# Edge stage of a graph layer: spherical factors of all edges loaded once, radial inputs loaded for seven steps at a time, and loops of fourteen steps on TensorE and ScalarE

## The chip, the cores and the metric

The kernel runs on one core of one Trainium2 chip. The metric is the device time of one execution in microseconds (us); lower is better. The kernel before the change was run three times: 1538.64, 1548.85 and 1547.23 us, median 1547.23 us. One further execution was recorded by the profiler; every row shown below is from that one.

## The reference

A layer norm of 3125 nodes with 256 features feeds a graph layer over 50,000 edges, whose result is added to the input; a feed-forward layer with one shared and eight routed experts (two per node) follows. The change touches the graph layer's work on edges:

```python
hid = silu(edge_length_embedded @ fc_w0 / sqrt(8))       # 8 radial inputs per edge
w = hid @ fc_w1 / sqrt(64)                               # wA, wB, wC, wD, 64 each
xs0, xs1 = h0[edge_src], h1[edge_src]                    # gathered node rows
sh0, sh1 = edge_attr[:, :1], edge_attr[:, 1:4]           # 4 spherical factors per edge
midA = wA * xs0 * sh0
midD = wD * einsum('euc,ec->eu', xs1, sh1) / sqrt(3)
midB = (wB * xs0)[:, :, None] * sh1[:, None, :]
midC = wC[:, :, None] * xs1 * sh0[:, None, :]
y0, y1 = segment_sum(mid0, edge_dst), segment_sum(mid1, edge_dst)
```

Edges come sorted by destination. All of it is 32-bit floating point.

## The kernel before

The program has five parts, one after the other with barriers between: a node stage (layer norm, the table `h_tab` of rows to gather, keys of the destinations), the edge stage, an update of the nodes, the shared expert with the writing of routing slots, and the routed experts. The change is in the edge stage (`edge_block`), with one load added to the node stage (`node_block`).

The edge stage has T = 98 steps of 512 edges (128 partitions by C = 4 columns). In a step:

- SyncE (SP, L506 to L517) loads two halves of the step's radial inputs, `e_st`, 8 partitions of 1 KB each (L513), as soon as TensorE's `hid_done` says that the step two before has used the buffer; then the step's spherical factors `sh_st`, 128 partitions of 64 bytes (L517), as soon as ScalarE's `hots_done` says the same of that buffer. These are the only waits in SP's loop, and it takes them strictly in this order.
- GpSimd (POOL, L538) gathers the source rows: four indirect DMAs of 128 rows into one of seven ring buffers, as soon as VectorE's products of seven steps before (`prod_done`) have left that buffer. Four ring buffers lie in a big weight tile, three are tiles of their own.
- TensorE (PE) computes the hidden radial layer (`hidden`, L681, a wait on `e_in`, the arrival of `e_st`), the radial weights (`radial`, L690, four matmuls), and the segment sum (`segment`, L702 and L706, four times one and three matmuls). Its loop body handles step t + 2 in `hidden`, t + 1 in `radial` and t in `segment`.
- ScalarE (ACT) applies the silu (L552) and multiplies the one-hot matrix `hot` by each of the four spherical factors of each column (`scale_hot`, L563): 16 activations of 128x64, each with a per-partition scale from `sh_st`.
- VectorE (DVE) adds a finished segment sum to the accumulator (`add_y`, L621, two instructions), builds the one-hot matrix of a later step (`one_hot`, L594), and forms the products of radial weights and gathered rows (`products`, L606, L608, L610).

Semaphores alone set the order between engines: `segment` waits for `hots_done`, `y_done` and `prod_done`; `add_y` waits for `seg_done`; `one_hot` of step j + 2 waits for `hots_done` of step j; POOL's gathers of step t wait for the products of step t - 7. TensorE and ScalarE have loops of two steps (48 turns and two steps outside), VectorE has a loop of fourteen steps, POOL's 98 steps are written out.

Of the kernel before, what the change touches and what calls it, by code (L numbers as in the profile page):

```python
# [14 lines left out]
P = 128  # L15
# [40 lines left out]
def at(i, n=1):  # L56
    return bass.ds(i, n)


def gnn_moe_kernel(nc, x, src_t, dst_t, dst_w, sh_t, ele_t, z_t, w_sc0, w_sc1, w_l0, w_l1, fc0, fc1, w_20, w_21,  # L60
# [11 lines left out]
    with ExitStack() as whole:  # L72
# [24 lines left out]
        with ExitStack() as graph:  # L97
            def gkeep(name, shape, dt=F32):
                return graph.enter_context(nc.sbuf_tensor(name, shape, dt))

            s_sb = gkeep("s_sb", [P, NT, FEAT])
            y_sb = gkeep("y_sb", [P, BLOCKS + 2, FEAT])
            zo = gkeep("zo", [P, NT])
            with ExitStack() as edges:
                def ekeep(name, shape, dt=F32):
                    return edges.enter_context(nc.sbuf_tensor(name, shape, dt))

                rounds_i = ekeep("rounds_i", [1, 1], I32)
# [26 lines left out]
def node_block(nc, v):  # L135
# [7 lines left out]
    src_sb, dst_all, w0, fc_w = v["src_sb"], v["dst_all"], v["w0"], v["fc_w"]  # L143
    assert NG % 2 == 1

    with ExitStack() as ctx:
# [42 lines left out]
        fc_in = sem("fc_in")  # L189
# [17 lines left out]
        def _(sp):  # L207
# [23 lines left out]
            for g in range(1, NG):  # L231
# [205 lines left out]
def edge_block(nc, v):  # L437

    src_sb, dst_all, w0, fc_w = v["src_sb"], v["dst_all"], v["w0"], v["fc_w"]
# [3 lines left out]
    h_tab, ele_t, sh_t, slots_d, out = v["h_tab"], v["ele_t"], v["sh_t"], v["slots_d"], v["out"]  # L443
# [7 lines left out]
    with ExitStack() as ctx:  # L451
# [6 lines left out]
        def sem(name):  # L458
# [12 lines left out]
        rows = [v["wlo0"][:, C * FEAT * i:C * FEAT * (i + 1)].bitcast(F32).rearrange("p (c a u) -> p c a u", c=C, a=4)  # L471
                for i in range(LENT)]
        rows += [sb(f"rows{i}", [P, C, 4, MUL])[:] for i in range(RING - LENT)]
# [13 lines left out]
        sh_in = [sem(f"sh_in{i}") for i in range(2)]  # L487
# [11 lines left out]
        def _(sp):  # L499
# [5 lines left out]
            with sp.Fori(0, R) as r:  # L505
                with sp.Fori(0, T // 2) as k:  # L506
                    for p in range(2):
                        t = k * 2 + p
                        first_edge = sp.snap(t * STEP)

                        sp.wait_ge(hid_done, r * T + t + 1)
                        for half in range(2):
                            sp.dma_start(e_st[p][NB * half:NB * (half + 1), :],  # L513
                                         ele_t[:, at(first_edge + PART * half, PART)]).then_inc(e_in[p], 16)
                        first_sh = sp.snap(t * (4 * C))
                        sp.wait_ge(hots_done, r * T + t + 1)
                        sp.dma_start(sh_st[p][:], sh_t[:, at(first_sh, 4 * C)]).then_inc(sh_in[p], 16)  # L517
# [26 lines left out]
        def _(act):  # L544
# [10 lines left out]
            def scale_hot(r, k, j, p):  # L555

                act.wait_ge(sh_in[p], 16 * (r * (T // 2) + k + 1))
# [13 lines left out]
            with act.Fori(0, R) as r:  # L571
                silu(r, 0, 0)
                silu(r, 1, 1)
                scale_hot(r, 0, 0, 0)
# [5 lines left out]
                scale_hot(r, T // 2 - 1, T - 1, 1)  # L580
# [90 lines left out]
        def _(pe):  # L671
# [5 lines left out]
            def hidden(r, k, j, p):  # L677

                pe.wait_ge(e_in[p], 32 * (r * (T // 2) + k + 1))
                pe.wait_ge(silu_done, r * T + j + 1)  # L680
                nc.tensor.matmul(psE[p][:, 0:PART], w0[:], e_st[p][:], start=True, stop=True  # L681
# [29 lines left out]
            with pe.Fori(0, R) as r:  # L711
                hidden(r, 0, 0, 0)
                hidden(r, 0, 1, 1)
# [1225 lines left out]
```

## Time and profile before

| what | value |
|---|---|
| runs | 1538.64, 1548.85, 1547.23 us, median 1547.23 us |
| the profiled execution's own time | 1540.11 us |
| its span, first to last instruction | 1538.3 us |
| node stage | from 0 to about 59 us |
| edge stage | from about 59 to 833 us |
| update of the nodes | from 833 to about 960 us |
| shared expert and routing slots | from about 960 to 1035 us |
| routed experts | to 1538 us |

Half of the span is the edge stage. The profile is read in this order: a table by stretches shows which engines are busy in which part; the waits of one engine show what ended its idle time ("remote" stands where the awaited instruction had ended long before by the profile's account, and "issue" where nothing was awaited that the profile shows); the timeline of one engine shows single instructions with the idle time ahead of them in brackets. Idle time of an engine that is not on the path to the end costs nothing.

### The profile page before, as it was taken

To read this page: it belongs to the slowest core of one execution; us is meant where nothing else is said; L and a number is where in the kernel's file an instruction comes from. 1 tells how busy PE (TensorE), PEld (TensorE's weight loads), DVE (VectorE), ACT (ScalarE), POOL (GpSimd) and SP (SyncE) were. 2 spreads that over 40 slices of the span, in tenths; PEclk is the share of its full clock that TensorE was granted. 3 is DMA by queue.
4 is the path that set the end of the run, shared out by engine and by line. 5 is a ranking of instruction groups with operands and counts; after the bars stand their busy time and mean duration, and the time that the engine had idled before them with its cause. 6 is when DMAs were issued, how large, how long until landed. Compare 5 with 4: busy or idle time off the path is not lost. (4 is left out here: it accounts for less than half of the span.)

```text
span 1538.3 us, 30513 instructions
## 1 busy us (share of the span) xinstructions
PE 1225.2 (80%) x8929; PEld 1024.3 (67%) x8929; DVE 765.4 (50%) x1842; ACT 721.9 (47%) x2353; POOL 615.8 (40%) x645
## 2 busy tenths in 40 slices
PE   4628788778787878877887889529979999999994
PEld 3416566556565655555666659429979999999994
DVE  6514354454543534444455777104436666666652
ACT  4615465556554645555566555205624344444331
POOL 3354444545554454554540000760013444444443
PEclk9758877988878887898889989759989999999997
DMA  4322222222222222222223455103222443433322
GB/s 145 103 84 69 75 59 74 78 65 82 67 76 72 61 76 63 71 75 67 77 67 96 169 191 160 47 10 97 73 93 61 92 92 76 95 93 70 69 42 31
DMA packets 91907, 125.53 MB, mean 82 GB/s; under 512 B 29278, under 2 KB 70670, under 8 KB 91712
## 3 DMA queue, kind: packets, MB, share of 16 engines
q0 software_dynamic: 31792, 67.29, 17.9%
q1 hardware_dynamic: 56128, 54.01, 11.3%
q10 hardware_dynamic: 3920, 3.41, 0.6%
q8 instruction: 33, 0.54, 0.1%
q14 instruction: 34, 0.28, 0.1%
HBM read 98.30 MB, written 26.36 MB: 81 GB/s over the span
## 5 line engine op out<-in xcount | busy, mean ns | idle before, releaser
L706 PE MATMUL psY<-prod,hots 128*64 128x128 f32 x2352 | 383.3, 318 | 92.3 <-issue 91.1
L706 PEld LDWEIGHTS psY<-prod,hots 128*64 128x64 f32 x2352 | 320.8, 162 | 126.0 <-issue 125.3
L563 ACT ACTIVATE hots<-hot,sh_st 128x64 f32<-128x64 f32 x1568 | 385.4, 334 | 4.6 <-issue 4.4
L702 PE MATMUL psY<-prod,hots 128*64 128x256 f32 x784 | 282.3, 475 | 38.5 <-issue 24.2
L538 POOL DMA_INDIRECT x_wlo<-h_tab,src_sb x224 | 214.0, 955 | 201.4 <-DVE prod L610 136.1
L621 DVE SCALAR_TENSOR_TENSOR y_sb<-psY,mask,y_sb 128x256 f32 x196 | 85.6, 478 | 354.3 <-remote 331.2
L538 POOL DMA_INDIRECT rows<-h_tab,src_sb x168 | 160.6, 956 | 167.7 <-DVE prod L610 119.0
L1718 ACT ACTIVATE q_hf<-q_psA,x_b 128x256 f32<-128x256 f32 x232 | 109.0, 474 | 217.8 <-PE q_psA L1277 206.8
L552 ACT ACTIVATE hid<-psE 128x256 f32<-128x256 f32 x98 | 36.9, 377 | 351.8 <-remote 285.5
L1669 POOL DMA_INDIRECT out_rows<-q_ob,q_index x58 | 98.5, 1698 | 184.5 <-DVE q_ob L1781 169.2
L702 PEld LDWEIGHTS psY<-prod,hots 128*64 128x64 f32 x784 | 97.2, 158 | 96.0 <-issue 83.1
L1846 PE MATMUL q_psB<-x_whi,q_hhi 128*128 128x256 f32 x464 | 135.7, 293 | 22.6 <-DVE x_wlo L1806 22.5
L690 PE MATMUL psW<-fc_w,hid 64*128 64x256 f32 x784 | 137.7, 462 | 17.2 <-issue 16.8
L1762 DVE CAST q_hhi<-q_hf 128x256 fp32r<-128x256 f32 x232 | 71.2, 311 | 138.8 <-ACT q_hf L1718 125.3
L1277 PE MATMUL q_psA<-q_xhi,x_whi 128*128 x464 | 134.1, 289 | 1.7 <-DVE q_xlo L1756 1.7
L1277 PE MATMUL q_psA<-q_xlo,x_whi 128*128 x464 | 134.0, 289 | 0.0
L1277 PE MATMUL q_psA<-q_xhi,x_wlo 128*128 x464 | 133.2, 287 | 0.0
L1846 PE MATMUL q_psB<-x_wlo,q_hhi 128*128 128x256 f32 x464 | 132.7, 286 | 0.0
L1846 PE MATMUL q_psB<-x_whi,q_hlo 128*128 128x256 f32 x464 | 132.1, 285 | 0.0
L690 PEld LDWEIGHTS psW<-fc_w,hid 64*128 64x128 f32 x784 | 80.5, 216 | 67.1 <-issue 47.9
L1846 PEld LDWEIGHTS q_psB<-x_whi,q_hhi 128*128 128x128 f32 x464 | 89.7, 193 | 24.3 <-issue 24.0
L681 PE MATMUL psE<-e_st,w 16*128 16x256 f32 x196 | 80.8, 495 | 22.5 <-DMA e_st<-in_ele_t 15.3
(212 smaller groups left out, 2339.4 us busy)
## 6 DMA issues: line engine op xcount, KB each, us to landing
x_raw<-in_w SPq DMA_DIRECT2D x18, 1024.0 KB, 6.1
x_wlo<-h_tab,src_sb POOLq DMA_INDIRECT x224
x_sb<-in_x SPq DMA_DIRECT2D x5, 640.0 KB, 5.5
h_tab<-x_sb ACTq DMA_DIRECT2D x5, 640.0 KB, 3.2
u_x<-in_x SPq DMA_DIRECT2D x5, 640.0 KB, 7.4
xnew_d<-u_x SPq DMA_DIRECT2D x5, 640.0 KB, 3.4
xn_d<-u_xn SPq DMA_DIRECT2D x5, 640.0 KB, 4.9
s_xnew<-xnew_d SPq DMA_DIRECT2D x5, 640.0 KB
```

Of the source, the lines that this page charges most:

```text
L538: pool.indirect_dma_start(out=rows[t % RING][:, c, :, :].rearrange("p a u -> p (a u)"), out_offset=None, in_=h_tab, in_offset=bass.Indirec ...
L563: ins = nc.scalar.activation(hots[p][:, c, n, :], hot[p][:, c, :], ACT.Copy, scale=sh_st[p][:, 4 * c + n:4 * c + n + 1])
L621: ins = nc.vector.scalar_tensor_tensor(out=acc, in0=psY[p][:, 0:FEAT], scalar=mask[:, half, at(j)], in1=acc, op0=ALU.mult, op1=ALU.add)
L681: nc.tensor.matmul(psE[p][:, 0:PART], w0[:], e_st[p][:], start=True, stop=True).then_inc(hid_done, 1)
L690: ins = nc.tensor.matmul(psW[p][:, c, :, :], hid[p][part, P * (c % 2):P * (c % 2) + P], fc_w[part, :, :], start=True, stop=True)
L702: nc.tensor.matmul(psY[p][0:SPAN, 0:FEAT], hots[p][:, c, 0, :], prod[p][:, c, 0:4, :].rearrange("p a u -> p (a u)"), start=(c == 0), stop= ...
L706: ins = nc.tensor.matmul(side[:, k::3 - k, :][:, 0:2, :], hots[p][:, c, k + 1, :], prod[p][:, c, 4::k + 1, :][:, 0:2, :], start=(c == 0 an ...
L1277: ins = nc.tensor.matmul(ps, w1_part(w, k, f), x(k), start=(n == 0), stop=(n == len(terms) - 1))
L1669: pool.indirect_dma_start(out=out, out_offset=bass.IndirectOffsetOnAxis(ap=index[m][:], axis=0), in_=ob[m][:], in_offset=None, compute_op= ...
L1718: nc.scalar.activation(hf[f][:], psA[f % 4][:, 0:TOK], ACT.Gelu, bias=b1_sb[:, e + 1, f:f + 1]).then_inc(gelu_done, 1)
L1762: nc.vector.tensor_copy(hhi[:, f, :], hf[f][:]).then_inc(hhi_done, 1)
L1846: ins = nc.tensor.matmul(psB[:, at(side), m, :].rearrange("p o f -> p (o f)"), a[:, f, P * m:P * m + P], w2_part(w, f), start=(f == 0 and ...
```

## The change

The spherical factors of all edges (`sh_all`, 128 partitions of 6,272 bytes) are loaded once by SP at the end of the node stage; `scale_hot` takes its scale from there, at a place that depends on the step's number. The radial inputs come for seven steps in one pair of DMAs, into two alternating buffers, and are waited for once in seven steps. TensorE and ScalarE get loops of fourteen steps (six turns, and fourteen steps outside). The ring's last three gather buffers move into a second big weight tile.

```diff
+                sh_all = ekeep("sh_all", [P, T, C, 4])
 ...
+            sp.dma_start(sh_all[:].rearrange("p t c n -> p (t c n)"), v["sh_t"]).then_inc(sh_in, 16)
             sp.wait_ge(fc_in, 16 * 6)
             sp.wait_ge(tab_in, 32)
+            sp.wait_ge(sh_in, 16)
 ...
-        e_st = [sb(f"e_st{i}", [2 * NB, PART]) for i in range(2)]
-        sh_st = [sb(f"sh_st{i}", [P, 4 * C]) for i in range(2)]
+        e_st = [sb(f"e_st{i}", [2 * NB, RING, PART]) for i in range(2)]
 ...
-        rows += [sb(f"rows{i}", [P, C, 4, MUL])[:] for i in range(RING - LENT)]
+        rows = [v[("wlo0", "whi0")[i // LENT]][:, C * FEAT * (i % LENT):C * FEAT * (i % LENT + 1)].bitcast(F32)
+                .rearrange("p (c a u) -> p c a u", c=C, a=4) for i in range(RING)]
 ...
-                with sp.Fori(0, T // 2) as k:
+                with sp.Fori(0, T // TURN) as k:
                     for p in range(2):
-                        t = k * 2 + p
-                        first_edge = sp.snap(t * STEP)
-
-                        sp.wait_ge(hid_done, r * T + t + 1)
+                        first_edge = sp.snap((k * 2 + p) * (RING * STEP))
+
+                        sp.wait_ge(hid_done, r * T + (k * 2 + p) * RING + 2)
                         for half in range(2):
-                            sp.dma_start(e_st[p][NB * half:NB * (half + 1), :],
-                                         ele_t[:, at(first_edge + PART * half, PART)]).then_inc(e_in[p], 16)
-                        first_sh = sp.snap(t * (4 * C))
-                        sp.wait_ge(hots_done, r * T + t + 1)
-                        sp.dma_start(sh_st[p][:], sh_t[:, at(first_sh, 4 * C)]).then_inc(sh_in[p], 16)
+                            sp.dma_start(e_st[p][NB * half:NB * (half + 1), :, :],
+                                         ele_t[:, at(first_edge, RING * STEP)].rearrange(
+                                             "b (t h e) -> b t h e", t=RING, h=2)[:, :, half, :]).then_inc(e_in[p], 16)
 ...
-            def scale_hot(r, k, j, p):
-
-                act.wait_ge(sh_in[p], 16 * (r * (T // 2) + k + 1))
+            def scale_hot(r, j, p):
+
 ...
-                                                   scale=sh_st[p][:, 4 * c + n:4 * c + n + 1])
+                                                   scale=sh_all[:, at(j), c, n:n + 1].rearrange("p o n -> p (o n)"))
 ...
-                with act.Fori(0, T // 2 - 1) as k:
-                    silu(r, k * 2 + 2, 0)
-                    scale_hot(r, k, k * 2 + 1, 1)
-                    silu(r, k * 2 + 3, 1)
-                    scale_hot(r, k + 1, k * 2 + 2, 0)
+                with act.Fori(0, T // TURN - 1) as k:
+                    for q in range(TURN):
+                        turn_of(r, k, q)
+                for q in range(TURN - 2):
+                    turn_of(r, T // TURN - 1, q)
 ...
-            def hidden(r, k, j, p):
-
-                pe.wait_ge(e_in[p], 32 * (r * (T // 2) + k + 1))
+            def hidden(r, k, q):
+
+                j, p, part = k * TURN + q, q % 2, q // RING
+                if q % RING == 0:
+                    pe.wait_ge(e_in[part], 32 * (r * (T // TURN) + k + 1))
 ...
-                with pe.Fori(0, T // 2 - 1) as k:
-                    for p in range(2):
-                        t = k * 2 + p
-                        hidden(r, k + 1, t + 2, p)
-                        radial(r, t + 1, 1 - p)
-                        segment(r, t, p)
+                with pe.Fori(0, T // TURN - 1) as k:
+                    for q in range(TURN):
+                        turn_of(r, k, q)
+                for q in range(TURN - 2):
+                    turn_of(r, T // TURN - 1, q)
```

What the two engines that the change rewrites most then have to issue is shown by their instructions in program order. First ScalarE's loop before, from the silu of one step (L552) to the jump back (L575): a row ending in x16 stands for sixteen instructions in a row, and ISA and REGISTER_ALU are instructions on registers.

```order
L551 REGISTER_ALU
L552 ACTIVATE hid<-psE 128x256
L557 ISA
L558 ISA
L563 ACTIVATE hots<-hot,sh_st 128x64 x16
L549 ISA
L551 REGISTER_ALU
L552 ACTIVATE hid<-psE 128x256
L557 ISA
L563 ACTIVATE hots<-hot,sh_st 128x64 x16
L575 REGISTER_ALU
L575 COMPARE_AND_BRANCH
```

The same place in the changed kernel, the beginning of ScalarE's loop, with the silu now at L549 and the scaled one-hot at L559:

```order
L548 REGISTER_ALU
L549 ACTIVATE hid<-psE 128x256
L554 ISA
L559 ISA
L559 ACTIVATE hots<-hot,sh_all 128x64
L559 ISA
L559 ACTIVATE hots<-hot,sh_all 128x64
L559 ISA
L559 ACTIVATE hots<-hot,sh_all 128x64
L559 ISA
L559 ACTIVATE hots<-hot,sh_all 128x64
```

Each of the sixteen activations of a step now has one register instruction ahead of it, which works out the place of its scale; the waits for `sh_st` are gone, and the loop grows from 12 such rows to 492.

SP's loop before (two steps per turn), up to the second step's wait for `hots_done`, the last row:

```order
L513 ISA
L513 DMA e_st<-in_ele_t 8x256
L513 ISA
L513 DMA e_st<-in_ele_t 8x256
L517 ISA
L517 DMA sh_st<-in_sh_t 128x16
L511 ISA
L513 ISA
L513 DMA e_st<-in_ele_t 8x256
L513 ISA
L513 DMA e_st<-in_ele_t 8x256
L517 ISA
```

And SP's whole loop in the changed kernel (fourteen steps per turn):

```order
L512 ISA
L512 DMA e_st<-in_ele_t 8x7x256
L512 ISA
L512 DMA e_st<-in_ele_t 8x7x256
L510 ISA
L512 ISA
L512 DMA e_st<-in_ele_t 8x7x256
L512 ISA
L512 DMA e_st<-in_ele_t 8x7x256
L506 REGISTER_ALU
L506 COMPARE_AND_BRANCH
```

Three DMAs per step become four per fourteen steps, 294 in all become 28 and one in the node stage.

## Rows read from the trace of the kernel before

**Rows 1.** Stretches: each engine's busy us (instructions), granted clock, DMA share, GB/s.
```profile
370.00:500.00 130.00, 103.57 (x702) 74.80 (x703) 59.88 (x101) 68.25 (x277) 65.19 (x68) 0.84 0.26 73
...
800.00:833.00 33.00, 31.30 (x311) 25.88 (x307) 25.58 (x43) 28.11 (x115) 1.96 (x3) 1.00 0.27 79
```

**Rows 2.** Costliest groups: busy us, mean ns, idle before and its releaser.
```profile
L563 ACT ACTIVATE hots<-hot,sh_st 128x64 f32<-128x64 f32 x1568 | 385.4, 334 | 4.6 <-issue 4.4
...
L621 DVE SCALAR_TENSOR_TENSOR y_sb<-psY,mask,y_sb 128x256 f32 x196 | 85.6, 478 | 354.3 <-remote 331.2
...
L681 PE MATMUL psE<-e_st,w 16*128 16x256 f32 x196 | 80.8, 495 | 22.5 <-DMA e_st<-in_ele_t 15.3
```

**Rows 3.** POOL's timeline, gathers: start, duration, operation [idle before, releaser].
```profile
116.33 0.94 POOL L538 DMA_INDIRECT x_wlo<-h_tab,src_sb  x1 [10.47 <-DVE prod L610]
...
387.62 1.13 POOL L538 DMA_INDIRECT x_wlo<-h_tab,src_sb  x1 [4.93 <-DVE prod L610]
...
402.38 0.94 POOL L538 DMA_INDIRECT rows<-h_tab,src_sb  x1 [4.88 <-DVE prod L610]
...
411.29 0.95 POOL L538 DMA_INDIRECT rows<-h_tab,src_sb  x1 [0.30 <-issue]
...
418.26 1.18 POOL L538 DMA_INDIRECT rows<-h_tab,src_sb  x1 [6.03 <-DVE prod L610]
...
791.68 1.13 POOL L538 DMA_INDIRECT rows<-h_tab,src_sb  x1 [4.83 <-DVE prod L610]
```

**Rows 4.** DVE's timeline: the add after each burst, and one one-hot.
```profile
111.99 0.88 DVE L621 SCALAR_TENSOR_TENSOR y_sb<-psY,mask,y_sb 128x256 f32 x2 [23.87 <-remote]
...
397.84 0.88 DVE L621 SCALAR_TENSOR_TENSOR y_sb<-psY,mask,y_sb 128x256 f32 x2 [6.39 <-remote]
...
403.48 0.43 DVE L594 TENSOR_TENSOR hot<-iota_row,key 128x256 f32<-128x256 f32 x1 [1.13 <-ACT hots L563]
...
413.92 0.88 DVE L621 SCALAR_TENSOR_TENSOR y_sb<-psY,mask,y_sb 128x256 f32 x2 [7.68 <-remote]
```

**Rows 5.** PE's timeline inside one burst.
```profile
410.83 0.38 PE L702 MATMUL psY<-prod,hots 128*64 128x256 f32 x1 [0.99 <-issue]
```

**Rows 6.** The later stretch of scatters: by stretch, by line L1401, PE's timeline.
```profile
1005.00:1010.00 5.00, 0.00 (x0) 0.00 (x0) 0.00 (x0) 0.00 (x0) 3.78 (x5) 0.50 0.03 3
...
L1401 POOL DMA_INDIRECT slots_d<-meta_i,pos_i x50: 965/969/2008, 961.2 to 1025.6; - x50
...
1031.81 0.37 PE L1284 MATMUL s_psB<-x_whi,s_hhi 128*128 128x256 f32 x1 [1.03 <-issue]
```

**Rows 7.** SP's timeline: the last pair of radial loads in two bursts.
```profile
392.50 1.04 SPq L513 DMA_DIRECT2D e_st<-in_ele_t  x2
...
409.35 1.44 SPq L513 DMA_DIRECT2D e_st<-in_ele_t  x2
```

**Rows 8.** ACT's timeline: sixteen scaled one-hots, and two activations of the node stage.
```profile
403.50 3.92 ACT L563 ACTIVATE hots<-hot,sh_st 128x64 f32<-128x64 f32 x16
...
28.64 0.47 ACT L361 ACTIVATE x_sb<-node_psH,zi 128x256 f32 x1
29.00 0.48 ACT L363 ACTIVATE s_sb<-node_psH,zs 128x256 f32 x1
```

**Rows 9.** DMA issues: tile, count, KB each, us to landing; SP's timeline.
```profile
x_sb<-in_x SPq DMA_DIRECT2D x5, 640.0 KB, 5.5
...
u_wr<-in_w_r SPq DMA_DIRECT2D x1, 8.0 KB, 1.8
...
21.93 0.34 SPq L235 DMA_DIRECT2D span_all<-span_d  x1
```

**Rows 10.** DMA queues of instruction loads from 145 to 850 us: packets, MB, share.
```profile
q14 instruction: 8, 0.07, 0.0%
q8 instruction: 2, 0.03, 0.0%
```

**Rows 11.** SP's waits: us in total, times, longest.
```profile
SPq L522 <- DMA x_raw<-in_w: 7.5, 1, 7.5
```

More of the change, by code:

```diff
@@ L142, in node_block @@
     block_f, mask, residue = v["block_f"], v["mask"], v["residue"]
-    src_sb, dst_all, w0, fc_w = v["src_sb"], v["dst_all"], v["w0"], v["fc_w"]
+    src_sb, dst_all, w0, fc_w, sh_all = v["src_sb"], v["dst_all"], v["w0"], v["fc_w"], v["sh_all"]
     assert NG % 2 == 1
@@ L188, in node_block @@
         z_in, w_in, dst_in, tab_in = sem("z_in"), sem("nw_in"), sem("dst_in"), sem("tab_in")
-        fc_in = sem("fc_in")
+        fc_in, sh_in = sem("fc_in"), sem("sh_in")
         x_in = [sem(f"x_in{g}") for g in range(NG)]
@@ L437, in edge_block @@
 def edge_block(nc, v):
-    src_sb, dst_all, w0, fc_w = v["src_sb"], v["dst_all"], v["w0"], v["fc_w"]
+    src_sb, dst_all, w0, fc_w, sh_all = v["src_sb"], v["dst_all"], v["w0"], v["fc_w"], v["sh_all"]
     raw, w_in, iota_row = v["raw"], v["w_in"], v["iota_row"]
@@ L442, in edge_block @@
     block_f, mask, residue = v["block_f"], v["mask"], v["residue"]
-    h_tab, ele_t, sh_t, slots_d, out = v["h_tab"], v["ele_t"], v["sh_t"], v["slots_d"], v["out"]
+    h_tab, ele_t, slots_d, out = v["h_tab"], v["ele_t"], v["slots_d"], v["out"]
     PART = STEP // 2
@@ L466, in edge_block @@
         low_row = sb("low_row", [1, T], I32)
-        e_st = [sb(f"e_st{i}", [2 * NB, PART]) for i in range(2)]
-        sh_st = [sb(f"sh_st{i}", [P, 4 * C]) for i in range(2)]
+        e_st = [sb(f"e_st{i}", [2 * NB, RING, PART]) for i in range(2)]
         hid = [sb(f"hid{i}", [P, PART]) for i in range(2)]
         LENT = WW // (C * FEAT)
-        rows = [v["wlo0"][:, C * FEAT * i:C * FEAT * (i + 1)].bitcast(F32).rearrange("p (c a u) -> p c a u", c=C, a=4)
-                for i in range(LENT)]
-        rows += [sb(f"rows{i}", [P, C, 4, MUL])[:] for i in range(RING - LENT)]
+        rows = [v[("wlo0", "whi0")[i // LENT]][:, C * FEAT * (i % LENT):C * FEAT * (i % LENT + 1)].bitcast(F32)
+                .rearrange("p (c a u) -> p c a u", c=C, a=4) for i in range(RING)]
         prod = [sb(f"prod{i}", [P, C, 8, MUL]) for i in range(2)]
@@ L486, in edge_block @@
         e_in = [sem(f"ee_in{i}") for i in range(2)]
-        sh_in = [sem(f"sh_in{i}") for i in range(2)]
         row_in = [sem(f"row_in{i}") for i in range(RING)]
@@ L573, in _, with turn_of @@
                 silu(r, 1, 1)
-                scale_hot(r, 0, 0, 0)
-                with act.Fori(0, T // 2 - 1) as k:
-                    silu(r, k * 2 + 2, 0)
-                    scale_hot(r, k, k * 2 + 1, 1)
-                    silu(r, k * 2 + 3, 1)
-                    scale_hot(r, k + 1, k * 2 + 2, 0)
-                scale_hot(r, T // 2 - 1, T - 1, 1)
+                scale_hot(r, 0, 0)
+                def turn_of(r, k, q):
+                    silu(r, k * TURN + q + 2, q % 2)
+                    scale_hot(r, k * TURN + q + 1, (q + 1) % 2)
+                with act.Fori(0, T // TURN - 1) as k:
[3 more added lines that the diff above has]
+                    turn_of(r, T // TURN - 1, q)
+                scale_hot(r, T - 1, 1)
         @block.vector
@@ L675, in _ @@
             pe.sem_inc(seg_done, 2)
-            def hidden(r, k, j, p):
-                pe.wait_ge(e_in[p], 32 * (r * (T // 2) + k + 1))
+            def hidden(r, k, q):
+                j, p, part = k * TURN + q, q % 2, q // RING
+                if q % RING == 0:
+                    pe.wait_ge(e_in[part], 32 * (r * (T // TURN) + k + 1))
                 pe.wait_ge(silu_done, r * T + j + 1)
-                nc.tensor.matmul(psE[p][:, 0:PART], w0[:], e_st[p][:], start=True, stop=True
+                nc.tensor.matmul(psE[p][:, 0:PART], w0[:], e_st[part][:, q % RING, :], start=True, stop=True
                                  ).then_inc(hid_done, 1)
@@ L711, in _, with turn_of @@
             with pe.Fori(0, R) as r:
-                hidden(r, 0, 0, 0)
-                hidden(r, 0, 1, 1)
+                hidden(r, 0, 0)
+                hidden(r, 0, 1)
                 radial(r, 0, 0)
-                with pe.Fori(0, T // 2 - 1) as k:
-                    for p in range(2):
-                        t = k * 2 + p
-                        hidden(r, k + 1, t + 2, p)
-                        radial(r, t + 1, 1 - p)
-                        segment(r, t, p)
+                def turn_of(r, k, q):
+                    j = k * TURN + q
+                    hidden(r, k + (q + 2) // TURN, (q + 2) % TURN)
+                    radial(r, j + 1, (q + 1) % 2)
+                    segment(r, j, q % 2)
+                with pe.Fori(0, T // TURN - 1) as k:
[3 more added lines that the diff above has]
+                    turn_of(r, T // TURN - 1, q)
                 radial(r, T - 1, 1)
```

## The prediction

> **What bounds the kernel now.** I read the table by stretches first, then the costliest groups, then the timelines of POOL, VectorE (DVE) and ScalarE (ACT) in one stretch of the edge stage. The table says that from 370 to 500 us no engine is full: TensorE (PE) 103.57 of 130 us, at a granted clock of 0.84 between the levels of 1.2 and 2.4 GHz, ACT 68, POOL 65, DVE 60; from 800 to 833, where only 1.96 us of gathers are left, PE is busy for 31.30 of 33 us at full clock [rows 1]. So the steps are held up while gathers run. The groups say where: DVE's add (L621) stands idle for 354.3 us ahead of it, 331.2 of them "remote", an awaited matmul that the profile holds to have ended long before [rows 2].
>
> POOL's timeline shows the rhythm. Gathers run in bursts of eight, two steps' worth: from 402.38 to 411.29 + 0.95, then an idle time that ends with DVE's products, and the next burst at 418.26 [rows 3]. DVE's add that waited through this burst starts at 413.92, 11.54 us after the burst's start; in the burst at 387.62 it starts at 397.84, 10.22 after it [rows 3, 4]. From the add to the next burst it is 4.34 us (418.26 - 413.92) and 4.54 (402.38 - 397.84): add, one-hot, products, POOL's wake-up. Hence two kinds of cycle: 15.9 us (418.26 - 402.38) and 14.8 (402.38 - 387.62). Between 116.33 and 791.68 POOL's timeline has 38 full bursts of eight, 27 with the longer cycle and 11 with the shorter; 348 gathers, 87 steps, in 675.35 us, 7.76 per step.
>
> In the second half of a burst PE issues one matmul after 0.99 us of "issue" instead of back to back [rows 5], and what it finished is not seen by DVE until the burst ends. The same holds for the 50 scatters from 961.2 us on: PE issues nothing from 1005 to 1010 and is back at 1031.81, 70.6 us or 1.41 per scatter, with hardly any other transfer (3 GB/s) [rows 6]; 11.54 / 8 is 1.44, 10.22 / 8 is 1.28. I take it that POOL's indirect DMAs in a row hold up PE, ACT and SP and their signals, for 1.3 to 1.4 us per DMA. The change leaves all of these gathers in place, so **the cycle stays**, and the question is what it does at its edges.
>
> **The change, part by part.** The sum is made against the profiled execution's own 1540.11 us, which is 7.1 us (0.5%) under the median of the runs, 1547.23.
>
> (1) Spherical factors. 98 loads go, and SP's wait on `hots_done` with them. No engine has a wait of note for their landing: ACT's L563 stands idle for 4.6 us in all [rows 2]. In their place one load of 803 KB in the node stage behind L235 at 21.93 us; a 640 KB load takes 5.5 us [rows 9], so this one lands by about 30 us in a stage that lasts to 59: 0 (bounds 0 and +2, if it delays the table's stores).
>
> (2) SP's slots in the burst. Where the last radial load of a burst is issued by 5.7 us after its start, as at 392.50 (4.9 after 387.62), 10 of 14 cycles are short; where it is later, as at 409.35 (7.0), 23 of 24 are long [rows 3, 7]. Either SP's instructions take places from PE in the burst, or a late burst is late for both. The change takes nearly all of them out. If they are the cause, all 38 behave like the first kind: 27 short cycles instead of 11, 16 x 1.2 = 19 us. If not, 0. I take half, -10, since the trace shows the company and not the cause. Bounds 0 and -32 (27 x 1.2).
>
> (3) Radial loads, seven steps in one pair. Before, PE waited 15.3 us for them [rows 2], most of it at the stage's start, ahead of the gathers' first hold that ends at 111.99 [rows 4] whatever happens earlier. Now SP waits until `hidden` of the step just before is done, one step of notice instead of two. Where this signal is held by a burst, the load is issued when the hold ends and lands about 2 us later (an 8 KB load takes 1.8 [rows 9]); `radial` and `segment` of the step between cover most of that. PE's queue behind the wait holds radial and segment, and DVE's products wait for them. 13 such loads by 0 to 0.7 us, against as much saved: 0 (bounds -5 and +5).
>
> (4) ACT's register instructions, one per activation. Sixteen take 3.92 us now, one per 0.239 us; two activations of the node stage with a register instruction between them start 0.36 us apart, though they are four times as wide [rows 8]. So a step's sixteen take between 3.92 and 5.8 us. I take little more than 3.92, because DVE's two adds also have register work between them and still take 0.44 us each [rows 4]. In a cycle ACT's idle time covers it: it finished its sixteen at 407.42, well inside the burst. One-hots do wait for ACT (L594 at 403.48, 1.13 us [rows 4]), but the products behind it have some 1.3 us until POOL's second four gathers need them. Where there are no gathers, from 800 us on, nothing covers it beyond PE's own pace: 115 activations are 6.8 steps in 33 us, 4.9 per step, against ACT's 3.92 + 0.38: +1 (bounds 0 and +10).
>
> (5) Loops. 48 jumps back on PE and ACT become 6 each. In the long stretch only ten packets of instructions were loaded, by engines whose code runs on [rows 10]; VectorE's loop of fourteen steps needs none. PE's loop becomes seven times longer, ACT's grows to some 490 rows. +1 (bounds 0 and +25, from rival C).
>
> (6) The end. SP issues the weights for the update some 25 us earlier, beside the last gathers. It had its last wait for them, 7.5 us [rows 11], while PE was still at work: 0. Where the ring's last three buffers lie changes no transfer: 0.
>
> Sum: -10 + 1 + 1 = -8, **1532 us**; against the median that is -1.0%.
>
> **The rivals.** A: SP's instructions are what makes a cycle long. All 27 long cycles get short: 1540 - 32 = 1508. For it speaks 23 of 24; against it, that four early ones were long too. Chance 0.17.
>
> B: without SP's small loads the hold disappears, or the pair of steps breaks up into single steps. Eight gathers then follow at 1.25 us each, 5 to 6 us per step: 87 x 2 = -170, 1370. Against it speak the scatters, which hold PE without any such load [rows 6]. Chance 0.06.
>
> C: the longer loops do not stay in the engines, and each of the 12 jumps back waits for a load. An 8 KB load takes 1.8 us [rows 9]; one such wait per jump is +22, two are +43: 1555 to 1583. It decides if ACT's or PE's loop is longer than what they hold; for it speaks only the size, against it that DVE's loop of fourteen steps is not loaded again, and that both engines have idle time in every burst to hide part of it. The Trainium skill, page "Runtime: NRT & Kernel Launch", section "Instruction fetch mechanics", states the rule against this change: instruction memory is filled in sequence, most engines hold 512 instructions and PE 2048, and a taken branch to a place outside that window waits for a fetch. By that page ACT's loop of some 500 instructions lies just at the border and PE's inside; no row here shows a jump that waits. Chance 0.20.
>
> D: slower by much. ACT's two rounds of sixteen after a hold run longer, and the second no longer ends before the next hold begins. At 418.26 the burst starts; PE slowed about 7 us into the burst before (it was slow at 410.83, 8.5 after 402.38 [rows 3, 5]), so from about 425. ACT's two rounds and two silus from 413.9 take 8.3 us now, to 422.2; at 0.36 each they take 12.1, to 426. Then the tail of the one-hots waits for the end of the hold, and segment, add and products follow 2 to 3 us later in each of some 40 cycles: about +100, 1640. It decides from 0.33 us per activation on. Chance 0.12.
>
> **How the numbers follow.** My forecast, 1532 with its own range of 1518 to 1548, has chance 0.45. About 1% is what a measurement of this kernel can tell from no change: 1531.8 and 1562.7 around 1547.23. Of the forecast's share 0.20 lies below, 0.25 within. A and B are faster (0.23); C is within for half of its chance (0.10) and slower for the other half; D is slower. Faster 0.43, same 0.35, slower 0.22. The range reaches to A and to the middle of C and leaves out B and D: 1498 (A with the lower bounds of the small terms) to 1568.
>
> **What would show it.** Right: POOL's bursts still of eight, cycles of 14.8 and 15.9 with more of the former, DVE's "remote" idle time still above 280 us. Step 2 is wrong if the shares of the two cycles stay 11 to 27 or all turn short. Step 4 is wrong if sixteen activations take over 4.5 us. Step 5 is wrong if instruction packets in the edge stage go well beyond ten. Step 3 is wrong if PE's wait for `e_st` grows above 15 us. The whole is wrong if bursts become four gathers long, or a third length of cycle appears.

## The result, and the profile after

The changed kernel takes 1512.29 us (median of ten runs, 1507.58 to 1516.77) against 1548.04 of the kernel before (ten runs, 1538.64 to 1554.59). The ratio is 0.9774, 95% interval 0.9743 to 0.9805: 36 us, 2.3% faster. The forecast was 1532, 1.0% faster. The time lies in the stated range, but the gain is more than twice the one forecast, and outside the likeliest case's own range of 1518 to 1548; 1508, the price of rival A, is nearer. Half of the 1.0% was a difference of bases: the sum takes 8 us, 0.5%, off a profiled execution that is itself 7 us under the median.

The profiled execution took 1508.55 us, its span is 1506.8. DVE's last add ends the edge stage:

```profile
801.84 0.88 DVE L622 SCALAR_TENSOR_TENSOR y_sb<-psY,mask,y_sb 128x256 f32 x2 [2.47 <-PE psY L709]
```

That is at 802.7, where the edge stage before ended at 833: 30 of the 31.5 us between the two spans. From there to the end it is 704.1 us, before 705.2. The gain is in the edge stage alone.

POOL's timeline of the changed kernel shows what happened to the cycles of [rows 3] (start, duration, operation, idle before):

```profile
466.27 1.13 POOL L535 DMA_INDIRECT x_wlo<-h_tab,src_sb  x1 [4.91 <-DVE prod L611]
...
475.24 0.95 POOL L535 DMA_INDIRECT x_wlo<-h_tab,src_sb  x1 [0.31 <-issue]
480.94 1.13 POOL L535 DMA_INDIRECT x_wlo<-h_tab,src_sb  x1 [4.75 <-DVE prod L611]
...
495.70 1.13 POOL L535 DMA_INDIRECT x_whi<-h_tab,src_sb  x1 [4.69 <-DVE prod L611]
```

The bursts are still of eight, and the cycles are 14.67 and 14.76 us. Of 40 full bursts 39 have the shorter cycle, where 11 of 38 had it: 26 long cycles fewer, at 1.2 us each, are 31 us, the whole gain of the stage. DVE's timeline of the first of these cycles shows why it is shorter:

```profile
470.76 0.88 DVE L622 SCALAR_TENSOR_TENSOR y_sb<-psY,mask,y_sb 128x256 f32 x2 [1.86 <-remote]
471.56 0.42 DVE L595 TENSOR_TENSOR hot<-iota_row,key 128x256 f32<-128x256 f32 x1
477.71 0.96 DVE L607 TENSOR_TENSOR prod<-psW,x_wlo 128x768 f32<-128x768 f32 x1 [5.74 <-remote]
```

The hold ends as late as before: DVE goes on at 477.71, 11.44 us after the burst's start, where it was 11.54 in the long cycle of [rows 4]. But what waits for its end now is the products. The add and the one-hot ran at 470.76, 4.49 us after the burst's start, so only 3.23 us lie between the end of the hold and the next burst (480.94), not 4.34. Two other short cycles begin at 368.78 and 146.92:

```profile
377.60 0.88 DVE L622 SCALAR_TENSOR_TENSOR y_sb<-psY,mask,y_sb 128x256 f32 x2 [5.54 <-remote]
...
380.40 0.96 DVE L607 TENSOR_TENSOR prod<-psW,x_wlo 128x768 f32<-128x768 f32 x1 [1.60 <-remote]
...
157.16 0.88 DVE L622 SCALAR_TENSOR_TENSOR y_sb<-psY,mask,y_sb 128x256 f32 x2 [6.26 <-remote]
```

In the first the add comes out at 8.82 us and the products at 11.62; in the second the add comes out at 10.24 and nothing waits after it. Of the 39 short cycles 31 end with the products, 11.4 to 11.8 us after the burst's start, and 8 with the add, at 9.5 to 10.2. So signals come through during the hold too, one after the other: in 34 of the 38 bursts in which the add waits its wait ends at about 4.5, 5.9, 7.3, 8.8 or 10.2 us, some 1.4 us apart, which is the hold's length per DMA. A long cycle is one in which the add comes out last, later than 11 us: 27 before, 1 now. DVE's waits show the shift for the whole stage:

```profile
DVE y_sb L622 <- remote: 208.3, 36, 26.7
DVE prod L607 <- remote: 117.2, 38, 6.6
```

Before, 331.2 us of "remote" stood ahead of the adds [rows 2]; now it is 208.3 there and 117.2 ahead of products. The hold has not gone; the add gets through it earlier, and in most cycles the products take the last place.

ACT's sixteen activations take as long as in [rows 8], and PE waits for radial loads as long as in [rows 2] (the second row is the page's, of the costliest groups):

```profile
472.33 3.91 ACT L559 ACTIVATE hots<-hot,sh_all 128x64 f32<-128x64 f32 x16
...
L684 PE MATMUL psE<-e_st,w 16*128 16x256 f32 x196 | 81.4, 500 | 19.3 <-DMA e_st<-in_ele_t 15.4
```

The instruction queues, from 145 to 810 us, carry more than in [rows 10]:

```profile
q14 instruction: 41, 0.34, 0.2%
q8 instruction: 8, 0.13, 0.1%
```

### The profile page after: what moved, and what is told of

Its sections match the earlier page's. It is cut to its first block and busy times, and to the rows that moved or that the text cites. A ratio compares the mean times of both kernels' runs of the same rounds, so it can differ in the third digit from the quotient of the medians.

```text
span 1506.8 us, 30496 instructions
## 1 busy us (share of the span) xinstructions
PE 1196.5 (79%) x8929; PEld 1002.8 (67%) x8929; DVE 764.8 (51%) x1842; ACT 720.9 (48%) x2353; POOL 620.0 (41%) x645
## 5 line engine op out<-in xcount | busy, mean ns | idle before, releaser
L709 PE MATMUL psY<-prod,hots 128*64 128x128 f32 x2352 | 358.1, 306 | 81.5 <-issue 80.3
L559 ACT ACTIVATE hots<-hot,sh_all 128x64 f32<-128x64 f32 x1568 | 384.3, 336 | 3.6 <-issue 3.6
L709 PEld LDWEIGHTS psY<-prod,hots 128*64 128x64 f32 x2352 | 301.6, 155 | 116.0 <-issue 115.1
L705 PE MATMUL psY<-prod,hots 128*64 128x256 f32 x784 | 265.7, 456 | 44.9 <-issue 36.9
L535 POOL DMA_INDIRECT x_wlo<-h_tab,src_sb x224 | 217.3, 970 | 194.3 <-DVE prod L611 133.2
L535 POOL DMA_INDIRECT x_whi<-h_tab,src_sb x168 | 162.7, 968 | 143.5 <-DVE prod L611 97.1
L622 DVE SCALAR_TENSOR_TENSOR y_sb<-psY,mask,y_sb 128x256 f32 x196 | 85.4, 477 | 235.8 <-remote 208.3
L549 ACT ACTIVATE hid<-psE 128x256 f32<-128x256 f32 x98 | 37.5, 382 | 324.4 <-remote 219.6
L705 PEld LDWEIGHTS psY<-prod,hots 128*64 128x64 f32 x784 | 97.0, 153 | 96.8 <-issue 84.6
L693 PE MATMUL psW<-fc_w,hid 64*128 64x256 f32 x784 | 142.0, 479 | 18.1 <-issue 18.1
L684 PE MATMUL psE<-e_st,w 16*128 16x256 f32 x196 | 81.4, 500 | 19.3 <-DMA e_st<-in_ele_t 15.4
```

Of the source, the lines that this page charges most:

```text
L535: pool.indirect_dma_start(out=rows[t % RING][:, c, :, :].rearrange("p a u -> p (a u)"), out_offset=None, in_=h_tab, in_offset=bass.Indirec ...
L622: ins = nc.vector.scalar_tensor_tensor(out=acc, in0=psY[p][:, 0:FEAT], scalar=mask[:, half, at(j)], in1=acc, op0=ALU.mult, op1=ALU.add)
L684: nc.tensor.matmul(psE[p][:, 0:PART], w0[:], e_st[part][:, q % RING, :], start=True, stop=True).then_inc(hid_done, 1)
L693: ins = nc.tensor.matmul(psW[p][:, c, :, :], hid[p][part, P * (c % 2):P * (c % 2) + P], fc_w[part, :, :], start=True, stop=True)
L705: nc.tensor.matmul(psY[p][0:SPAN, 0:FEAT], hots[p][:, c, 0, :], prod[p][:, c, 0:4, :].rearrange("p a u -> p (a u)"), start=(c == 0), stop= ...
L709: ins = nc.tensor.matmul(side[:, k::3 - k, :][:, 0:2, :], hots[p][:, c, k + 1, :], prod[p][:, c, 4::k + 1, :][:, 0:2, :], start=(c == 0 an ...
```

## The experiments

Ratios are to the kernel before on the same chip (its median there was between 1550 and 1568 us), with 95% intervals. "Long cycles" are counted in POOL's timeline of each profile, among full bursts of eight, as in the prediction; a burst ends where POOL pauses for more than 1 us. In each of the sixteen profiles with bursts of eight, the long cycles are those in whose burst the add comes out later than 11 us, with one exception in e14_half_rows.

**Which part made the gain.** Three kernels do one part each. e1_factors keeps radial loads per step and loops of two steps:

```diff
 # the kernel before, with sh_all loaded in the node stage
-                        first_sh = sp.snap(t * (4 * C))
-                        sp.wait_ge(hots_done, r * T + t + 1)
-                        sp.dma_start(sh_st[p][:], sh_t[:, at(first_sh, 4 * C)]).then_inc(sh_in[p], 16)
...
-                act.wait_ge(sh_in[p], 16 * (r * (T // 2) + k + 1))
...
-                                                   scale=sh_st[p][:, 4 * c + n:4 * c + n + 1])
+                                                   scale=sh_all[:, at(j), c, n:n + 1].rearrange("p o n -> p (o n)"))
```

> The kernel before with the spherical factors of all edges loaded once, and nothing else of the change that takes time: radial loads per step and loops of two steps stay (196 of SP's 294 small loads remain). Theory S (SP's small loads take turns from PE's signals while gathers hold the engines): part of the gain, 1520 to 1540 us, with some 10 to 20 of the 38 bursts of eight still in the 15.9 us cycle. Theory F (the factors' load, 128 rows of 64 bytes with a wait on ScalarE, is all of it): 1510 to 1516, no long cycles. Theory L (the loops of fourteen steps and the fewer jumps made the gain): 1540 to 1550, as before.

1526.06 us, ratio 0.986 (0.978 to 0.995), 8 of 42 cycles long. Part of the gain, and more long cycles gone than the time shows.

e2_radial takes the change's radial loads and PE's loop, and keeps the factors' load:

```diff
 # the kernel before, with the change's hidden() and PE loop
+                    for q in range(TURN):
+                        if q % RING == 0:
+                            ...
+                            sp.wait_ge(hid_done, r * T + (k * 2 + part) * RING + 2)
+                            ...  # two loads of seven steps
                         t = k * TURN + q
                         sp.wait_ge(hots_done, r * T + t + 1)
                         sp.dma_start(sh_st[q % 2][:], sh_t[:, at(first_sh, 4 * C)]).then_inc(sh_in[q % 2], 16)
```

> The kernel before with radial inputs seven steps at a time and PE's loop of fourteen steps; the factors are still loaded per step, and ScalarE's loop stays at two steps (98 factor loads and 28 radial loads in the edge stage). Theory S: part of the gain, 1515 to 1535. Theory F: no gain, 1540 to 1550, 25 or more long cycles. Theory L, if PE's loop is what counts: 1510 to 1520.

1514.74 us, ratio 0.975 (0.967 to 0.982), 3 of 41 long: the whole gain, with a load per step still there. That is the lower end of theory S, and within theory L for PE's loop, which the next kernel rules out.

e3_loops has only the loops:

```diff
-                with pe.Fori(0, T // 2 - 1) as k:
+                with pe.Fori(0, T // TURN - 1) as k:
...
-                with act.Fori(0, T // 2 - 1) as k:
+                with act.Fori(0, T // TURN - 1) as k:
```

> The kernel before with loops of fourteen steps on PE and ScalarE alone; all of SP's loads as before. Theories S and F: 1540 to 1555, the long cycles stay (25 or more); a cost of loading the longer loops again would show here as up to +10. Theory L: 1508 to 1518.

1543.26 us, ratio 0.996 (0.993 to 1.000), 20 of 43 long: next to nothing, and no loss either. No run moves the ring's last three buffers alone. e1 and e2 contain that move and e3 doesn't; f1, below, contains it and is at 0.998, so by itself it can hardly be the gain.

**Putting SP's work back.** In e4_idle_factors SP loads the factors per step again, into a tile that nobody reads:

```diff
 # the changed kernel, SP's loop
+                        sp.wait_ge(hots_done, r * T + t + 1)
+                        sp.wait_ge(idle_in[q % 2], 16 * (r * (T // 2) + k * RING + q // 2 + 1))
+                        sp.dma_start(idle[q % 2][:], v["sh_t"][:, at(first_sh, 4 * C)]).then_inc(idle_in[q % 2], 16)
```

> The changed kernel with the factors' load per step put back on SP, behind the same wait on ScalarE's signal, into a tile that nobody reads or waits for. Theory S: part of the gain is lost, 1520 to 1540. Theory F: all of it is lost, 1540 to 1550, 25 or more long cycles. Theory L: still 1508 to 1518.

1528.95 us, ratio 0.984 (0.977 to 0.992), 16 of 40 long. e6_idle_radial does the same with the radial loads:

```diff
+                        sp.wait_ge(hid_done, r * T + t + 1)
+                        sp.wait_ge(idle_in[q % 2], 32 * (r * (T // 2) + k * RING + q // 2 + 1))
+                        for half in range(2):
+                            sp.dma_start(idle[q % 2][NB * half:NB * (half + 1), :],
+                                         ele_t[:, at(first + PART * half, PART)]).then_inc(idle_in[q % 2], 16)
```

> The changed kernel with the radial loads per step put back on SP (two of 8 x 1 KB behind hid_done), into a tile that nobody reads or waits for. Measured so far: with the factors put back 16 of 40 cycles are long, with only the factors taken out of the kernel before 8 of 42. Theory S (SP's loads take the turns, each alike): two loads per step cost as much as, or more than, one: 1525 to 1545, 10 to 25 long cycles. If instead the wait of PE for the radial loads was what made cycles long, nothing waits for these: 1508 to 1516.

1525.93 us, ratio 0.984 (0.977 to 0.990), 15 of 40 long: loads for which no engine that computes waits cost time. e5_idle_waits has SP's waits without the loads:

```diff
+                        sp.wait_ge(hid_done, r * T + t + 1)
+                        sp.wait_ge(hots_done, r * T + t + 1)
+                        sp.sem_inc(idle_done, 1)
```

> The changed kernel with SP waiting, per step, on the two signals that it waited for before the change (hid_done and hots_done) and counting up a semaphore, but issuing no DMA for it. Theory D (the issue of a small DMA is what takes a turn from PE's signals): 1508 to 1516, as the change. Theory I (any instruction of SP in the burst does): half of the gain or more goes, 1525 to 1545, with 15 or more long cycles of about 40.

1514.79 us, ratio 0.976 (0.970 to 0.982), 5 of 43 long: as the change. It is the loads, not SP's waking up and waiting; whether their issue or the signals of their landing, these runs don't tell. The intervals of e4 and e6 meet that of the change (0.974 to 0.981); that such loads cost time rests on the counts of long cycles and on the next two kernels.

f1_one_row and f2_all_rows put one load per step back, for 84 of the 98 steps, with a single wait and a place of its own for each, of one row or of 128:

```diff
+                                sp.wait_ge(hots_done, r * T + t + 1)
+                                sp.dma_start(idle[0:1, at(first_sh, 4 * C)], v["sh_t"][0:1, at(first_sh, 4 * C)]).then_inc(idle_in, 16)
 # f2_all_rows: 0:128 in both places
```

> The changed kernel with one small load per step put back on SP for 84 of the 98 steps, behind the wait on ScalarE's signal, of one row of 64 bytes, each to its own unread place (so that no second wait is needed). If the issue of a DMA is what counts: as f2_all_rows, within 5 us. If the 128 descriptors or their traffic count: 1508 to 1516, as the change, and f2 above it by 8 or more.

> As f1_one_row with 128 rows of 64 bytes per load. If a single load per step costs what e4_idle_factors lost: 1522 to 1532 and 12 to 18 long cycles. If the second wait of e4_idle_factors was part of it, and one load with one wait is as harmless as in e2_radial: 1510 to 1518 and under 6 long cycles.

f1: 1564.27 us, ratio 0.998 (0.994 to 1.001), 24 of 36 long; f2: 1550.62, ratio 0.988 (0.982 to 0.993), 25 of 40 long. So it is not a larger number of rows or bytes that costs. That the kernel with one row of 64 bytes is slower than that with 128 rows was foreseen by neither theory and stays unexplained; of the 15.3 us between the two profiled spans 8.0 lie in the edge stage (its last adds end at 853.2 and 845.2 us), the rest behind it, where the two kernels are the same.

**ScalarE's register instructions.** f2 and e2_radial both have one factor load per step, with 0.988 and 0.975. They differ in ACT: f2 has the change's register instructions and its long loop. (They differ too in that f2's loads are read by nobody.) e11_idle_static (e4) and e12_static (the change) fix the place of the scale and leave out the factors of all other steps:

```diff
-                                                   scale=sh_all[:, at(j), c, n:n + 1].rearrange("p o n -> p (o n)"))
+                                                   scale=sh_all[:, 0, c, n:n + 1])
```

> As e4_idle_factors (the changed kernel with the factors' load per step back on SP, unread), but ScalarE takes every step's scales from step 0 of the loaded factors, so it has no register instruction ahead of its activations (the scales of all other steps are left out). Theory S with SP's loads alone: 1525 to 1532, some 16 long cycles of 40, as e4. Theory A (ScalarE's register instructions take turns from PE too, which is why e4 lost more than e2_radial): 1510 to 1518, under 6 long cycles.

> The changed kernel with ScalarE's scales taken from step 0 for all steps, hence without its register instructions (the other steps' factors are left out). Theory S: 1508 to 1516, as the change, since no cycle is long that could get short. Theory A: the same here, or up to 10 us less if they also delay what follows a hold.

e11: 1506.20 us, 8 of 39 long; e12: 1488.23, 3 of 41 long. These times can't be compared as a whole: with other factors the tokens go to other experts, and what follows the edge stage took 686.4 and 687.8 us instead of 704.1. By the count of long cycles e11 lies between e4 (16 of 40) and e2 (3 of 41). So the question was put again with the right factors. g1_idle_short gives f2 ACT's short loop, g2_radial_actloop gives e2 the long one, g3_act_unrolled writes ACT's 98 steps out in the changed kernel, so that every place is known:

```diff
 # g1: f2 with
+                with act.Fori(0, T // 2 - 1) as k:
 # g2: e2 with
+                with act.Fori(0, T // TURN - 1) as k:
 # g3: the changed kernel with
-                with act.Fori(0, T // TURN - 1) as k:
+                for k in range(T // TURN):
```

> As f2_all_rows (the changed kernel with one unread load of 128 rows per step back on SP), with ScalarE's loop back at two steps; its sixteen register instructions per step stay. If they are what makes one load per step costly: ratio to the kernel before 0.985 to 0.99, as f2, 12 or more long cycles. If ScalarE's long loop does: 0.972 to 0.978, under 6.

> As e2_radial (radial inputs seven steps at a time, factors per step as before, no register instructions on ScalarE), with ScalarE's loop at fourteen steps. If the register instructions are what makes one load per step costly: ratio 0.972 to 0.978, as e2. If ScalarE's long loop does: 0.984 to 0.99.

> The changed kernel with ScalarE's 98 steps written out, so that every scale's place is known and no register instruction stands ahead of an activation; all else as the change. If the register instructions take turns in the hold even without SP's loads: ratio 0.955 to 0.97. If not: 0.975 to 0.98, as the change; code loading of 98 written-out steps could add up to +10 us.

On one chip: g1 1546.57 us, ratio 0.985 (0.978 to 0.992), 27 of 37 long; g2 1525.02, 0.975 (0.969 to 0.982), 5 of 43; g3 1505.28, 0.962 (0.956 to 0.968), 2 of 43. The long loop makes no difference, with (g1 against f2) or without the register instructions (g2 against e2). The register instructions do, though sixteen activations take 3.91 to 3.93 us with or without them. Written out, ACT's steps have no jumps either, but e12 keeps the loop: with 704.1 us behind the edge stage instead of its 687.8 it would be at 0.963, and e11, likewise, at 0.976 (estimates), next to g3 and e2. Without the register instructions the change would be worth 3.8%. All results by the two counts:

| SP's loads per step | no register instructions on ACT | sixteen per step |
|---|---|---|
| 3 | 1 (before), 0.996 (e3) | |
| 2 | | 0.986 (e1), 0.984 (e6) |
| 1 | 0.975 (e2), 0.975 (g2) | 0.984 (e4), 0.985 (g1), 0.988 (f2), 0.998 (f1, one row) |
| 0 | 0.962 (g3) | 0.977 (the change), 0.976 (e5) |

**What the hold goes by.** e14_half_rows halves the rows of each gather from the eighth step on, f4_two_gathers the number of gathers (and DVE's count of those it waits for). Both leave half of the rows out:

```diff
 # e14
-                            out=rows[t % RING][:, c, :, :].rearrange("p a u -> p (a u)"), out_offset=None, in_=h_tab,
+                            out=rows[t % RING][0:64 if t >= RING else P, c, :, :].rearrange("p a u -> p (a u)"), ...
 # f4
-                    for c in range(C):
+                    for c in range(C if t < RING else C // 2):
```

> The changed kernel with gathers of 64 rows instead of 128 from step 7 on (the other half of the rows is left as it was, so half of the gathered rows are left out). If the hold goes by the rows or bytes that an indirect DMA moves: it shortens with them, bursts are shorter, 1250 to 1400 us. If it goes by the number of indirect DMAs: 1490 to 1516.

> The changed kernel with two gathers of 128 rows per step instead of four from step 7 on (half of the rows are left out, as in e14_half_rows, which halved the rows of each gather and kept the hold: first one-hot cycle still 14.8 to 16.1 us). If the hold goes by the number of indirect DMAs: two steps' burst is four DMAs, steps of 4.5 to 5.5 us as without gathers, edge stage shorter by 150 us or more, 1300 to 1360. If it goes by something else of the step: 1450 to 1516.

e14: 1543.38 us, ratio 0.987 (0.981 to 0.993), 29 of 39 cycles long. Halving the rows shortens nothing; the time is even above the 1490 to 1516 expected if the number counts, since the long cycles are back, with SP's and ACT's instructions those of the change. Why is not known. POOL's timeline has gathers a little closer together and the cycle as long as ever, 16.07 us:

```profile
314.07 1.08 POOL L535 DMA_INDIRECT x_whi<-h_tab,src_sb  x1 [5.43 <-DVE prod L611]
...
322.68 0.90 POOL L535 DMA_INDIRECT x_wlo<-h_tab,src_sb  x1 [0.31 <-issue]
330.14 1.15 POOL L535 DMA_INDIRECT x_wlo<-h_tab,src_sb  x1 [6.56 <-DVE prod L611]
```

f4: 1256.06 us, ratio 0.802 (0.798 to 0.806), below the 1300 expected at least. The table by stretches (columns as in [rows 1]) has PE full at full clock while gathers run, and DVE's waits from 110 to 545 us have no "remote" left:

```profile
370.00:500.00 130.00, 128.08 (x1203) 102.33 (x1202) 103.78 (x173) 120.19 (x489) 54.45 (x58) 1.00 0.22 62
...
DVE y_sb L622 <- PE psY L709: 48.9, 95, 1.8
DVE prod L607 <- PE psW L693: 32.5, 77, 1.2
```

Both kernels gather the same number of rows. The hold goes by the number of indirect DMAs and by how closely they follow one another, not by rows.

**A version that beats both.** If so, the gathers of two steps should not run in one piece. One more wait on POOL, in e7_lag7 and e8_lag4 on the changed kernel and in e10_before_lag4 on the kernel before:

```diff
                     pool.wait_ge(prod_done, (r * T + t) * 2 + 2)
+                    if t >= 4:
+                        pool.wait_ge(seg_done, r * T + t - 4 + 1 + 2)
 # e7_lag7: 7 for 4 in both places
```

> The changed kernel with one more wait on POOL: the four gathers of step t start only when the segment sum of step t - 7 is done, so that four gathers, not eight, follow one another. The first seven steps' 28 gathers still run in one piece. Theory H (indirect DMAs in a row hold PE, ScalarE and SP, and four are too few for it): steps of 5.4 to 6.2 us instead of 7.4, 1360 to 1420 us. Rival: the hold is 1.4 us per indirect DMA however they are spaced, and the wait only adds to it: 1500 to 1560.

> As the one before, but step t's gathers wait for the segment sum of step t - 4, so that only 16 gathers run in one piece at the beginning. Theory H: another 10 to 25 us less than with seven, since the first hold (60 to 112 us) gets shorter: 1340 to 1405. Rival: as there, and gathers four steps ahead come too late in places: 1500 to 1600.

> The kernel before with the one wait on POOL of e8_lag4 and nothing else of the change. If spacing the gathers does the same without the change: 1420 to 1450. If SP's small loads still take turns within bursts of four: 1440 to 1480, 20 to 60 above e8_lag4.

e7: 1434.00 us, ratio 0.924 (0.918 to 0.930); e8: 1421.81, 0.918 (0.912 to 0.924); e10: 1438.29, 0.919 (0.914 to 0.924). e7 and e8 lie above the ranges expected of theory H, 1360 to 1420 and 1340 to 1405. POOL's timeline of e8 still has pairs of steps in one piece among single steps; here such a pair, from its first gather to its eighth, and the next step:

```profile
407.39 0.94 POOL L537 DMA_INDIRECT x_whi<-h_tab,src_sb  x1 [2.19 <-issue]
...
416.14 0.94 POOL L537 DMA_INDIRECT x_whi<-h_tab,src_sb  x1 [0.30 <-issue]
419.85 0.94 POOL L537 DMA_INDIRECT x_whi<-h_tab,src_sb  x1 [2.77 <-issue]
```

This pair takes 12.46 us; the single steps after it take 6.4 to 6.6. The expected 5.4 to 6.2 was too hopeful, since the hold is not gone (DVE's waits of e8):

```profile
DVE y_sb L624 <- remote: 124.8, 46, 6.4
DVE prod L609 <- remote: 102.4, 20, 8.3
```

A sum of 227 us of "remote" stands against 325 in the changed kernel. Part of the gain is at the start: the first piece has 16 gathers instead of 36, and the next gather comes at 85.1 us instead of 116.0 in the changed kernel, 31 us earlier. With this one wait the change itself is worth nothing that these runs can tell: e8's ratio is 0.918, e10's 0.919.

## Why the prediction was wrong

**What bounds the kernel: right.** DVE's remote idle time, cycles of two lengths, a hold that comes with POOL's indirect DMAs: f4 and e14 show it goes by their number. Rival B, that SP's small loads are the hold, fell: without them the bursts are still of eight, and 31 of the 40 end with products that wait 11.4 to 11.8 us. Its price for bursts broken up, 170 us, was near what another edit gave: e8 is 130 us (0.918) below the kernel before.

**Step 2, SP's slots: the step that failed, by its size.** It put -10 where 26 of 27 long cycles went, -31. The mechanism was right and its sign too: loads that nobody reads bring long cycles back (e4, e6, f2), waits alone don't (e5). The prediction saw that 23 of 24 bursts with a late load were long and then took half of 19 us, because a common cause was possible; the experiments show that the loads were not a mere companion. It also assumed that the mix of the early bursts, 10 short of 14, was the best to be had. What came was one of its signs that step 2 is wrong, "all turn short", and rival A's count and price: 1540 - 32 = 1508 against 1508.55 of the profiled execution. The stated range holds the time only because it was stretched down to this rival, which had a chance of 0.17.

Rival A's exact price is in part luck, since the count is a net of two effects. The bound of -32, all 27 long cycles made short, was no bound: without ACT's register instructions (g3) the three loads per step are worth 3.8%, by 1548 us some 59 us. In that profile ten of 43 cycles take 12.6 to 14.3 us, together some 13 us less than ten short ones. For the changed kernel such a third length was to refute the prediction; there it does not appear.

**Step 4, ACT's register instructions: +1 was wrong, and so was the reason.** The row on which the step would have been judged held: sixteen activations take 3.91 us. The cost is elsewhere: in the table, 0.977 against 0.962 and 0.985 to 0.988 against 0.975, 1.0 to 1.5%, some 15 to 23 us. Rival D's place for it, an ACT that runs out of time before the next hold, is not what the rows show, since ACT's rounds did not get longer. So the net of -36 us is about -59 from SP's loads and about +23 from ACT, by ratios from two chips; a forecast of -10 and +1, -9 for the two together, missed both.

**Step 5 and rival C.** Instruction packets went well beyond ten: 49 between 145 and 810 us. The step's sign of being wrong is there, and yet no time with it: e3 is at 0.996, g2 as fast as e2. The rule of the Trainium skill, page "Runtime: NRT & Kernel Launch", section "Instruction fetch mechanics", that a taken branch out of the window waits for a fetch, agrees with the count: over the whole run q14 goes from 34 packets to 64 where ACT has the long loop (e3, g2) and to 36 where PE alone has it (e2); q8 goes from 33 to 41 in all three, which is no more than the longer code once. What a fetch costs does not show in these times; in the changed kernel ACT is idle for 332 of the 743 us from 60 to 803.

**Steps 1, 3 and 6 held.** The first add after the first hold comes at 111.7 us (111.99 in [rows 4]), PE's wait for radial loads is 15.4 us (15.3 in [rows 2], so the sign "above 15" was met before the change already), and the rest after the edge stage is the same within 1.1 us.

**Two sums.** Rival A with the lower bounds of the small terms, 1508 - 5, is 1503 and not 1498. Rival C's two prices stand on two bases: 1555 is some 22 us above 1532, 1583 is 43 above 1540. Neither changes what was forecast.

What stays open: how the places in the hold, 1.4 us apart, are shared among the engines. A register instruction has no row of its own in the profile's views, and long cycles occur also in bursts without a load in the hold (e1's eight, where no load is issued between about 1.5 and 11.5 us). That SP's loads and ACT's register instructions decide how many cycles are long fits the kernels that gather all rows, but is a reading of their counts; e14, with the change's instructions on both engines and 29 long cycles of 39, shows that something in the gathers decides too. Why the kernel with one row (f1) is slower than that with 128 was not found.

## What to carry to other kernels

When a transfer engine holds up the others, count what each held engine has to issue, DMA starts and register instructions included, and not only how long its operations take: both cost here without the activations getting longer. A correlation of 23 of 24 in the rows deserved more than half of its price. And where the hold itself can be broken (here by one wait that spaces the gathers, 8%), do that first: it made the smaller edit worthless.

## What the runs showed of the hardware that was not expected

- Indirect DMAs issued 1.25 us apart hold PE, ScalarE and SP by their number: half the rows per DMA leaves nearly all cycles at 14.8 to 16.3 us, half the DMAs ends the hold altogether (PE 128.08 of 130 us busy at full clock).
- Within such a hold signals still come through one by one: most waits of DVE for the add end at about 4.5, 5.9, 7.3, 8.8, 10.2 or 11.6 us after the burst's start, some 1.4 us apart.
- Register instructions between activations cost 1.0 to 1.5% of the run while the sixteen activations keep their 3.91 us.
- In this place loads of one row of 64 bytes cost no less than loads of 128 rows (ratio 0.998 against 0.988).
- A loop of ACT that brings some 30 more packets of instructions (e3) cost no time that could be measured here.
